# Attention and routed feed-forward: a new step order in the attention stage, fillers on three queues, and constant products on TensorE

## What was changed

In attention DVE's two additions a batch become two accumulating transfers from DRAM into x, issued by GpSimd, the second after the first has landed. The row sum comes with the maximum on DVE, ACT does the division as a scaled copy, and the column of ones is no longer multiplied. The preparation of a pair and the routing of the pairs before stand at other steps on every engine, the choice of experts is cut in two parts and moved to the next pair's steps, layer-norm statistics run one pair further ahead, and the scatters are issued six and two. The PSUM banks of attention are shared out anew (`turned`). In the second routed layer SyncE still sends 5 fillers ahead of the first gather; GpSimd sends 6 instead of 16, and ACT sends the other 18, one per group of rows, where it sent 8 ahead of its first group; SyncE waits for them in blocks of 6. In both routed layers PE multiplies constants 24 times before its first group.

```diff
...
 QN = 64
-PAD1, PAD2 = 5, 13
+PAD1, PAD2, BLOCK = 5, 11, 6
+assert (PAIRS + 1 - PAD2) % BLOCK == 0
 assert all(nq % 4 == 3 and nq <= QN for nq in NQS)
...
-    return ps[:, t % 2, 0:D + 1]
+    return ps[:, t % 2, 0:D]
+def turned(q):
+    return bank(4 + (q not in (0, 3, 4)))
...
                 sp.wait_ge(R[1]["pad1"], 16 * (PAD2 - PAD1))
-            if n == PAD2:
-                sp.wait_ge(R[1]["pad2"], 16 * (PAIRS + 1 - PAD2))
+            for block in range(3):
+                if n == PAD2 + block * BLOCK:
+                    sp.wait_ge(R[1][f"pad{2 + block}"], 16 * BLOCK)
             fetch(l, n, n % 4)
...
-    def graph1(i):
-        for j in range(2):
-            load_y(2 * i + j, j)
-    graph1(0)
     load_adj(C, 0)
     load_adj(C, 1)
-    graph1(1)
     with sp.Fori(2, NP) as i:
-        graph1(i)
         load_adj(C, i)
...
+    def combine(i, k):
+        for j in range(2):
+            if k == 1:
+                pool.wait_ge(C[f"k{j}"], 16 * (i + 1))
+            b = 2 * i + j
+            nc.gpsimd.dma_start(xbatch(b), ys[bass.ds(b * N + k * TOK, N), :].rearrange("(p t) d -> p (t d)", t=T),
+                                accum_op=ALU.add).then_inc(C[f"{'ky'[k]}{j}"], 16)
     def body_c(i, o):
-        if has(i + 1):
-            norm_power(i + 1)
+        if has(i + 2):
+            combine(i + 2, 0)
+            combine(i + 2, 1)
         if has(i - 1):
...
         if has(i - 2):
-            scatter(1, i - 2, o)
+            scatter(1, i - 2, o, 0, 6)
+        if has(i + 2):
+            norm_power(i + 2)
+        if has(i - 2):
+            scatter(1, i - 2, o, 6, TP)
...
         put_back(0, n, n % 4)
+    for k in range(4):
+        pool.wait_ge(M[0][f"sc{k}"], 16 * (GS[0] // P) * len(range(k, NQS[0], 4)))
+    for i in range(2):
+        for k in range(K):
+            combine(i, k)
     norm_power(0)
+    norm_power(1)
     stream(pool, body_c)
     pool.wait_ge(R[1]["tab"], 1)
-    for e in range(PAD2, PAIRS + 1):
-        pad_dma(pool, 1, e).then_inc(R[1]["pad2"], 16)
+    for e in range(PAD1, PAD2):
+        pad_dma(pool, 1, e).then_inc(R[1]["pad1"], 16)
     with pool.Fori(0, NQS[1] // 4) as i:
...
             act.wait_ge(s_m, 2)
-            for e in range(PAD1, PAD2):
-                pad_dma(act, 1, e).then_inc(R[1]["pad1"], 16)
         hidden(0, 0)
         def body(n, k4):
+            if l == 1 and isinstance(n, int) and PAD2 + n <= PAIRS:
+                pad_dma(act, 1, PAD2 + n).then_inc(R[1][f"pad{2 + n // BLOCK}"], 16)
             hidden(n + 1, (k4 + 1) % 4)
-        groups(act, l, body, beside=(lambda e: (weights_hi(1, 2 * e), weights_hi(1, 2 * e + 1))) if l == 0 else None)
+        groups(act, l, body, beside=(lambda e: (weights_hi(1, 2 * e), weights_hi(1, 2 * e + 1))) if l == 0 else None,
+               lead=(0, 4)[l])
...
-    def copy_pt(b, t):
-        q = 4 * b + t
-        act.wait_ge(C["ptr"], q + 1)
-        wait(act, C["av"], q - 1)
-        nc.scalar.activation(part(3, t), bank(4 + t % 2), ACT.Copy).then_inc(C["pt"], 1)
+    def copy_pt(b, t, q):
+        act.wait_ge(C["ptr"], 4 * b + t + 1)
+        wait(act, C["av"], 4 * b + t - 1)
+        nc.scalar.activation(part(3, t), turned(q), ACT.Copy).then_inc(C["pt"], 1)
+    def divide(b, j, t):
+        if t == 0:
+            wait(act, C["add"], b - 1)
+        wait_alone(act, (C["rec"], 4 * b + t + 1), (C["av"], 4 * b + t + 1))
+        rec = rowb[j][:, 5 * T + t:5 * T + t + 1]
+        nc.scalar.activation(hpb[j][:, t * D:(t + 1) * D], av(t), ACT.Copy, scale=rec).then_inc(C["fin"], 1)
...
         pe.wait_ge(s_q, 2)
+        for _ in range(24):
+            nc.tensor.matmul(bank(7), low[:, P:2 * P], wx[l][0][:, 0:N], start=True, stop=True)
         regs = [[pe.alloc_register(f"expert{l}_{k}{s}") for s in range(1 + l)] for k in range(2)]
...
-    def turn_p(b, t):
-        q = 4 * b + t
-        pe.wait_ge(C["p"], q + 1)
-        wait(pe, C["pt"], q - 1)
+    def turn_p(i, q):
+        pe.wait_ge(C["p"], 8 * i + q + 1)
+        first = isinstance(i, int) and i == 0
+        more_g, more_r = has(i + 1), has(i - 2)
+        if q == 0:
+            if first:
+                pe.wait_ge(C["xt"], 1)
+            elif more_r:
+                pe.wait_ge(R[1]["x"], 2 * i - 2)
+            else:
+                pe.wait_ge(C["pt"], 8 * i - 3)
+        elif q == 1:
+            if first:
+                pe.wait_ge(C["xt"], 2)
+            else:
+                pe.wait_ge(C["pt"], 8 * i)
+        elif q == 3 and more_g:
+            pe.wait_ge(C["xt"], 2 * i + 3)
+        elif q == 5 and more_g:
+            pe.wait_ge(C["xt"], 2 * i + 4)
+        else:
+            pe.wait_ge(C["pt"], 8 * i + (0, 0, 2, 1, 4, 3, 6, 7)[q])
         for c in range(T):
-            last = nc.tensor.transpose(ps[:, 4 + t % 2, c * P:(c + 1) * P], part(2, t)[:, c * P:(c + 1) * P],
-                                       idf[:, :])
+            last = nc.tensor.transpose(turned(q)[:, c * P:(c + 1) * P], part(2, q % T)[:, c * P:(c + 1) * P], idf[:, :])
         last.then_inc(C["ptr"], 1)
...
             if has(i):
-                turn_p(2 * i + q // T, q % T)
+                turn_p(i, q)
             if q == 0 and has(p):
...
             if q == 0 and has(p - 1):
+                route_scores(1, p - 1)
+            if q == 1 and has(i + 1):
+                graph_t(C, i + 1, 0)
+            if q == 3 and has(i + 1):
+                project_c(2 * i + 2, 0)
+                graph_t(C, i + 1, 1)
+            if q == 3 and has(p - 1):
                 route_prefix(1, p - 1)
-            if q == 0 and has(i):
-                project_c(2 * i + 1, 1)
-            if q == 3 and has(i + 1):
-                graph_t(C, i + 1, 0)
-            if q == 4 and has(i + 1):
-                graph_t(C, i + 1, 1)
-                project_c(2 * i + 2, 0)
             if q == 5 and has(p):
-                route_t(1, p, 0, 1)
+                route_t(1, p, 0)
             if q == 6 and has(p):
-                route_scores(1, p)
+                route_t(1, p, 1)
+            if q == 7 and has(i + 1):
+                project_c(2 * i + 3, 1)
...
     project_c(0, 0)
+    project_c(1, 1)
     stream(pe, body_c)
...
-    def c_combine(i, j, k):
-        b = 2 * i + j
-        if k == 0:
-            dve.wait_ge(C[f"y{j}"], 16 * K * (i + 1))
-        else:
-            wait_alone(dve, (C["comb"], b * K + 1))
-        nc.vector.tensor_tensor(xbatch(b), xbatch(b), yb[j][:, k * N:(k + 1) * N], ALU.add).then_inc(C["comb"], 1)
...
         sv = ps[:, 2:4, :].rearrange("p k (h d) -> p (k h) d", h=2)
-        ch(nc.vector.tensor_copy(col(s1), sv[:, :, D:D + 1]))
-        ch(nc.vector.tensor_tensor(M_, M_, s1, ALU.add))
+        s1 = sv[:, :, D:D + 1]
+        ch(nc.vector.tensor_tensor(col(M_), col(M_), s1, ALU.add))
         ch(nc.vector.scalar_tensor_tensor(m_, M_, SLOPE, M_, ALU.mult, ALU.max))
-        nc.vector.tensor_tensor(r_[:, 0:T], s1, m_, ALU.subtract)
-        nc.vector.scalar_tensor_tensor(r_[:, T:2 * T], s1, SLOPE, m_, ALU.mult, ALU.subtract).then_inc(C["bias"], 1)
-    def take_max(b, t):
+        nc.vector.tensor_tensor(col(r_[:, 0:T]), s1, col(m_), ALU.subtract)
+        nc.vector.scalar_tensor_tensor(col(r_[:, T:2 * T]), s1, SLOPE, col(m_), ALU.mult, ALU.subtract).then_inc(C["bias"], 1)
+    def take_max(b, j, t):
         q = 4 * b + t
...
         wait(dve, C["ptr"], q - 1)
-        nc.vector.tensor_tensor(part(2, t), part(0, t), part(1, t), ALU.max).then_inc(C["p"], 1)
-    def divide(b, j, t):
-        dve.wait_ge(C["av"], 4 * b + t + 1)
-        rec = rowb[j][:, 5 * T + t:5 * T + t + 1]
-        ch(nc.vector.reciprocal(rec, av(t)[:, D:D + 1]))
-        nc.vector.tensor_scalar(hpb[j][:, t * D:(t + 1) * D], av(t)[:, 0:D], rec, None, ALU.mult
-                                ).then_inc(C["fin"], 1)
+        nc.vector.scalar_tensor_tensor(part(2, t), part(0, t), 1.0, part(1, t), ALU.mult, ALU.max,
+                                       accum_out=rowb[j][:, 3 * T + t:3 * T + t + 1]).then_inc(C["p"], 1)
+    def invert(b, j, t):
+        wait_alone(dve, (C["p"], 4 * b + t + 1))
+        nc.vector.reciprocal(rowb[j][:, 5 * T + t:5 * T + t + 1], rowb[j][:, 3 * T + t:3 * T + t + 1]).then_inc(C["rec"], 1)
...
             wait_alone(dve, (R[1][f"sc{w}"], 16 * TP * ((p - w) // 2)))
-        dve.wait_ge(C["fin"], 4 * b + 4)
+        dve.wait_ge(C["ex"], b + 1)
         ch(nc.vector.scalar_tensor_tensor(xbatch(b), hpb[j][:, :], 0.0, xbatch(b), ALU.max, ALU.add))
-        dve.wait_ge(C["ex"], b + 1)
-        ch(nc.vector.scalar_tensor_tensor(xrow(w, j * T, T), v3(mnb[j][:, :], D), -1.0, v3(xbatch(b), D), ALU.add, ALU.add), wait_alone)
+        nc.vector.scalar_tensor_tensor(xrow(w, j * T, T), v3(mnb[j][:, :], D), -1.0, v3(xbatch(b), D), ALU.add, ALU.add
+                                       ).then_inc(C["add"], 1)
...
             if has(i):
-                take_max(2 * i + q // T, q % T)
-            if q < 2 and has(p):
```

(169 more changed lines are left out.)

1 line of the change is left out of this document (removed).

## The program it belongs to

```python
x = x + _L0_gnn_ref(_layernorm(x), adj, ...)   # neighbour mean
x = x + _L0_ffn_ref(_layernorm(x), ...)        # top 2 of 8 experts, hidden 512, weighted
x = x + _L1_gnn_ref(_layernorm(x), adj, W, a)  # attention, below
x = x + _L1_ffn_ref(_layernorm(x), ...)        # top 2 of 8 experts, hidden 256, unweighted

def _L1_gnn_ref(h, adj, W, a):
    Wh = jnp.einsum('bnf,of->bno', h, W)
    s1, s2 = Wh @ a[:128, 0], Wh @ a[128:, 0]
    e = jax.nn.leaky_relu(s1[:, :, None] + s2[:, None, :], negative_slope=0.2)
    e = jnp.where(adj == 0, -9e15, e)
    attention = jax.nn.softmax(e, axis=-1)
    return jax.nn.elu(jnp.einsum('bij,bjf->bif', attention, Wh))
```

## Baseline

| quantity | value |
| --- | --- |
| measured time, median of 3 | 1170.67 us |
| profiled execution: time, span | 1168.62 us, 1166.9 us |
| busy: PE, PEld | 801.7 us (69%), 634.7 us (54%) |
| busy: DVE, ACT, POOL | 821.5 us (70%), 564.8 us (48%), 532.2 us (46%) |
| mean granted TensorE clock of the span | 0.827 |
| first addition of expert outputs (attention begins) | at 519.70 us |
| first exponential of attention | at 543.35 us |
| table of the second routed layer written | at 907.36 us |
| first product of its experts | at 930.31 us |

### Its profile

The page is one execution under the profiler, slowest core; times in us unless marked ns, Lnnn a source line. Parts: engine busy times, 40 slices in busy tenths (PEclk is TensorE's granted clock), DMA queues, the critical chain, the costliest instruction groups (busy, mean ns, idle before and its releaser), DMA issues.

```text
span 1166.9 us, 26687 instructions
## 1 busy us (share of the span) xinstructions
PE 801.7 (69%) x6926; PEld 634.7 (54%) x6927; DVE 821.5 (70%) x2811; ACT 564.8 (48%) x1004; POOL 532.2 (46%) x504
## 2 busy tenths in 40 slices
PE   3276776466999999924656665667573198888886
PEld 2265665363666666613555664556462066666664
DVE  6898888844888888834678777778655076666674
ACT  3356554203666666606766665665641044444442
POOL 0017666761777776741002231331133545656655
PEclk9778777657999999966887777876965599999998
DMA  9723342145443343325211330420011953333331
GB/s 290 241 83 124 135 147 83 51 143 133 96 90 82 89 91 85 69 91 199 108 73 49 135 111 37 146 74 5 34 39 39 307 122 92 88 92 85 92 85 35
DMA packets 157961, 121.69 MB, mean 104 GB/s; under 512 B 105344, under 2 KB 121614, under 8 KB 157896
## 3 DMA queue, kind: packets, MB, share of 16 engines
q1 hardware_dynamic: 139528, 83.26, 25.7%
q0 software_dynamic: 17216, 35.46, 9.0%
q10 hardware_dynamic: 1152, 2.23, 0.5%
HBM read 61.23 MB, written 47.04 MB: 93 GB/s over the span
## 4 chain that ended last, share of the span: by engine, by line
PE 42%; issue 15%; DVE 12%; ACT 7%; POOL 6%; DMA 3%; SPq 1%; ACTq 1%; DVEq 0%; POOLq 0%
PE ps L919 6%; PE ps L938 5%; PE ps L921 5%; PE ps L920 5%; PE ps L939 5%; PE ps L940 5%; POOL slots L536 4%; PE ps L1000 3%; PE ps L930 3%; PE ps L989 2%; DVE stage L1413 2%; PE ps L825 2%; ACT stage L736 1%; ACT eb L692 1%; DVE stage L1389 1%
## 5 line engine op out<-in xcount | busy, mean ns | idle before, releaser
L692 ACT ACTIVATE eb<-ps,cw 128x256 f32<-128x256 f32 (+1 forms) x392 | 205.8, 557 | 210.6 <-PE ps L921 192.5
L1342 DVE TENSOR_TENSOR adjF<-eb,adjI 128x512 f16<-128x512 f32 x274 | 191.7, 700 | 36.9 <-ACT adjI L696 28.8
L938 PE MATMUL ps<-wx,adjI 128*128 x1096 | 199.3, 220 | 0.7 <-DVE adjF L1342 0.6
L940 PE MATMUL ps<-wx,adjF 128*128 x1096 | 198.3, 219 | 0.0
L939 PE MATMUL ps<-wx,adjI 128*128 x1096 | 198.2, 219 | 0.0
L1341 DVE CAST adjI<-eb 128x512 f16<-128x512 f32 x235 | 109.1, 464 | 106.1 <-ACT eb L692 103.0
L919 PE MATMUL ps<-rows,wx 128*128 128x256 f16 (+1 forms) x392 | 126.5, 323 | 67.1 <-DMA rows<-slots 33.7
L989 PE MATMUL ps<-cw,stage 128*128 128x128 f32 x256 | 56.6, 360 | 120.4 <-DVE stage L1413 120.0
L938 PEld LDWEIGHTS ps<-wx,adjI 128*128 128x128 f16 x1096 | 107.2, 98 | 36.4 <-issue 22.1
L920 PE MATMUL ps<-rows,wx 128*128 128x256 f16 (+1 forms) x392 | 125.9, 321 | 0.0
L921 PE MATMUL ps<-rows,wx 128*128 128x256 f16 (+1 forms) x392 | 125.7, 321 | 0.0
(11 more groups left out here) (199 smaller groups left out, 1831.1 us busy)
## 6 DMA issues: line engine op xcount, KB each, us to landing
adjI<-in_adj_dram SPq DMA_DIRECT2D x32, 1024.0 KB, 5.4
eb<-ys SPq DMA_DIRECT2D x32, 256.0 KB, 5.0
adjI<-slots SPq DMA_DIRECT2D x59, 130.0 KB
slots<-padr POOLq DMA_DIRECT2D x16, 272.0 KB, 5.6
stage<-in_L_ffn_W_dram SPq DMA_DIRECT2D x3, 1024.0 KB, 9.1
slots<-padr SPq DMA_DIRECT2D x9, 288.0 KB, 2.5
slots<-padr ACTq DMA_DIRECT2D x8, 272.0 KB
rows<-slots SPq DMA_TRANSPOSE x98
```

The costliest lines, as they stand in the source:

```text
L692: last = nc.scalar.activation(place(l, hbuf(q), c), place(l, bank(q), c), ACT.Gelu, bias=bias, scale=1.0 / WS)
L938: nc.tensor.matmul(o, hhi[k][:, at:at + P], weight(l, e, own, 1, 0), start=False, stop=False)
L940: last = nc.tensor.matmul(o, hlo[k][:, at:at + P], weight(l, e, own, 1, 0), start=False, stop=(c == 3 and h == g // P - 1))
L1342: nc.vector.tensor_tensor(lo, hbuf(q), hi, ALU.subtract).then_inc(S["lo"], 1)
```

## Expected

The prediction took attention to be bound by an in-order cycle ACT, DVE, PE with DVE fullest. Attention, fillers, constants and serial transfers summed as 1170.7 - 36 - 6 - 1 + 3 = 1131 us, range 1095 to 1168.

## Timing with the edit

The kernel now needs 5.9% less time.

The kernel after takes 1100.47 us (median of 4 runs, 1099.05 to 1101.82), the kernel before 1170.92 us (median of 4). The ratio is 0.9407, 95% interval 0.938 to 0.9433: faster by 5.9%, or 70 us.

A forecast was written before the change was run, and what follows sets the result against it.

The forecast's parts named there:

- the 36 us: Attention: a pair of batches falls by 4 to 5 us with DVE's moved work; eight pairs give 36 us.
- The stage is bound by a cycle with DVE the fullest member, and taking 5.6 us a pair off DVE gives 4 to 5 us: Attention: in-order cycle ACT, DVE, PE; four additions and eight divisions off DVE, 5.6 us a pair, mostly shorten it.
- DVE reaches the maximum late because it first does other work, and ACT is then held up: Attention: DVE's fixed order delays its maximum, which ends most of PE's idle time, 60 us in 180, 15 us a pair.
- Fewer fillers ahead of the first group: 6 us: Start of second feed-forward layer: 8 us of filler landing delay the first gathered rows; eleven fillers left there save 6 us.
- Constant products: 1 us: Before the experts: constant products on PE only lift the clock over the first groups, saving 1 us.
- Four transfers in series at the start of attention: 3 us: Start of attention: four transfers run in series, of which two were side by side before, costing 3 us more.
- The feared other side: Attention: late accumulating transfers on GpSimd hold DVE some 6 us a pair; with serial start about 1180 us; slower: chance 0.09.

## Afterwards

### Why the prediction got the direction right and the cause wrong

The forecast was 1131 us; it came out at 1100.5 us, inside the range of 1095 to 1168, 5.5 us from its lower end. The gain was 70 us, not 40, and attention gave 72 us of it, not 36. That the time fell into the range was luck as far as attention goes: the 36 us were worked out for DVE's moved work, which by itself gives nothing, and the new order of steps, which gives 47 us by itself, had no term in the sum.

**The main cause is the one step that now lies between PE's making of a result for the next pair and ACT's reading of it.** There are six such reads a pair: two copies of the transposed input, two of the projection Wh, two for the routing. With these alone put back one step (the second half of the routing thereby comes one step nearer to its making than it was before the change), and everything else as in the change, the kernel took 1171.5 us instead of 1100.5 us, the time of before. ACT works in its own order, and in the old order three of the reads asked in step q for a result that PE makes only behind the maximum of step q, which needs ACT's exponentials and DVE. A single read cost up to 6.3 us of standing, and all of them 88 us in the eight pairs; after it is 18 us. In that time ACT started no exponential, and DVE and PE ran dry behind it. With the new order alone, DVE's work left where it was, these waits were 47 us and the stretch from the first to the last of DVE's 64 maxima took 277 us, against 324 us before and 252 us after. The Trainium skill, PSUM — Partial Sum Buffer, section "Engine vs sequencer instructions", says that ScalarE's and VectorE's queues are strictly first in, first out. The traces agree: in the 5.0 us in which ACT stood for one such copy it started no exponential.

What stays open: the runs show that the gain needs the extra step, not that the step alone would give it in the kernel before. That was not tried; by the code both batches' transposed inputs and the routing share one PSUM bank there, so PE would have to wait for ACT's copy before it makes the next. Nor is the share of the TensorE clock separated: the granted clock over the stretch rose from 0.78 to 0.85 with the change, and PE's busy time fell from 206.0 to 175.1 us.

**"The stage is bound by a cycle with DVE the fullest member, and taking 5.6 us a pair off DVE gives 4 to 5 us": this step failed.** The work was sized a little high: moving it took 39 us off DVE between first and last maximum, 4.9 us a pair in the old order (237.8 to 198.3 us) as in the new one (230.9 to 191.9 us). Not in the sum were that the additions of the first two pairs lie ahead of this stretch and that the row sum costs DVE a read-out of 0.08 us per maximum. What failed is that it would shorten the cycle: with the work moved in the old order the kernel took 1170.6 us, against 1167.4 us of the kernel before on the same chip, and DVE waited 100 us for ACT's exponentials where it had waited 52. The moved work pays only once ACT no longer stands: in the new order without it the kernel took 1119.3 us, with the additions moved 1112.0 us, with the division too 1100.5 us. The Trainium skill, Perfetto Trace Analysis, section "Identifying Performance Opportunities", calls the engine with the highest occupancy the one to optimize first. Here that was DVE with 73%, and relieving it alone gave nothing, so the measurement decides. The same section goes on to look at the gaps on that engine, find what blocks it and make those dependencies start sooner. That is what the runs bear out: 52.1 of the 56.4 us that DVE stood ahead of its maxima ended with ACT's exponential, and ACT stood for PE.

**"DVE reaches the maximum late because it first does other work, and ACT is then held up": partly, and one link was missing.** PE's 60 us ahead of its transposes in 180 us were put down to DVE because DVE released it. One link further back DVE's own idle time, 23.9 of 27.6 us, was ended by ACT's exponential, and that row was not followed. DVE's own work counts too, as PE stood 120 us ahead of its transposes in the whole stage and DVE only 56 us ahead of its maxima, but it began to pay only in the new order. With the choice of experts in one long piece again the kernel took 1104.0 us, which can't be told from 1100.5 us.

**"Fewer fillers ahead of the first group: 6 us": right, a little small.** It was 8.1 us: the last filler ahead of the first rows landed in 4.4 us and not 7.9, and the rows in 2.6 us and not 5.6. With the old fillers back the stretch from table to first product was 22.3 us again, against 14.8.

**"Constant products: 1 us": nothing that can be measured.** Without them the kernel took 1102.2 us, within the scatter. In the second routed layer they end 7.3 us before the first real product, and that runs at a granted clock of 0.50 with and without them. In the first routed layer the first real product took 0.39 us instead of 0.61 us in five kernels in which PE stood 2.2 to 2.6 us behind the constants, but 0.61 us in the profile of the change itself, with 3.3 us. The Trainium skill, TensorE: Matmul & The Clock Gate, section "Part 1: The HAM clock gate", says that the slow state is the default and activity releases it. The trace agrees, with 0.78 over the constants of the second layer and 0.50 behind the idle 7.3 us.

**"Four transfers in series at the start of attention: 3 us": too small.** The first maximum came 8.5 us later, at 553.2 us. The first statistics began at 533.6 us and not at 523.6: the two additions of a batch now follow one another, and from the first issue to the second landing they took 16.8 us, beside the loads of the masks. From there to the first maximum it is 1.6 us less than before. The new order has a share that was not in the sum: with it and the additions left on DVE, the first statistics began at 523.9 us, as before, yet the first maximum came at 550.1 us, 5.4 us late, with the statistics of the second pair now ahead of the first scores.

**The feared other side, accumulating transfers that come late and hold DVE, did not occur.** They landed in 4.6 us (median) and are issued two pairs ahead, and no wait of DVE's statistics shows in the stretch from first to last maximum.

The sum as it came out, from start to end of the kernel (to the first maximum, first to last maximum, to the table of the second routed layer, to the first product of its experts, to the end): 8.5 - 72.1 + 0.3 - 8.1 + 2.5 = -68.9 us by the profiles.

### What to carry to other kernels

When several in-order engines pass tiles round, make a table of the step in which each result is made and the step in which it is read: a read in the step of its making makes the reader stand for the rest of the ring (here 40.3 us in 14 reads of the transposed input, 2.9 us each and up to 5.3 us), and everything behind it stands too. Follow an idle group back until its releaser is itself never idle or waits for something outside the ring; the first releaser named is often only the last link. Look for work to take off an engine after that: here it was worth nothing in the old order and 25 us in the new one.

### What the runs showed that was not expected

- Six reads moved by one step cost 71 us (1171.5 against 1100.5 us) with the same instructions and hardly changed busy times: ACT 223.2 and 220.6 us, DVE 193.4 and 191.9 us. PE's busy time was 199 us instead of 175 us for the same 1156 products, at a granted clock of 0.76 instead of 0.85 in the stretch: where PE paused more, its work was slower too.
- Putting 16 us of copies on ACT, the fullest engine after, still made the stretch 11.4 us shorter; DVE's busy time fell by 23 us with it (215.3 to 191.9 us), and ACT's waits from 59.2 to 31.0 us.
- An accumulating transfer of 256 KB from DRAM into SBUF landed in 4.6 us in the median, no slower than the plain load before (5.0 us), and cost GpSimd about 0.9 us to issue.
